# Mirrored attention offsets written by a transpose, one score subtraction for two sequences, and routing scores from logit differences

## What was changed

The mirror matrix is widened from 112 to 128 columns (a permutation of the 128 rows; its new columns copy slot 0 into slot 8, which VectorE then overwrites) and the product with it becomes a transpose. The subtraction of the maxima of two sequences becomes one instruction. The separate comparison of logits with their maximum is dropped: the score is worked out from `ld`, the differences that are made anyway, with a table `below` made once.

```diff
-    MIR = (HALF - 1) * H
+    MIR = HALF * H
...
-        rank, hit, score = (route(64 + 32 * i).rearrange("p (k e) -> p k e", k=G) for i in range(3))
+        rank, below, score = (route(64 + 32 * i).rearrange("p (k e) -> p k e", k=G) for i in range(3))
...
                     turn(ps_e[:, k, 0:HALF, :].rearrange("p o h -> p (o h)"), st)
-                    last = mm(ps_e[:, k, HALF + 1:H, :].rearrange("p o h -> p (o h)"), st, mirror[:, :], start=True, stop=True)
+                    last = mm(ps_e[:, k, HALF:H, :].rearrange("p o h -> p (o h)"), st, mirror[:, :], is_transpose=True, start=True, stop=True)
...
                 if g:
                     pe.wait_ge(s_z_rows, g)
-                    pe.wait_ge(s_hit_ps, g)
+                    pe.wait_ge(s_ld_sb, g)
...
             then(v.memset(start_mask, 1.0))
+            ts(below, iota_e[:, :, :], -float(2 * NE), None, ALU.add)
...
                 ks = slice(2 * half, 2 * half + 2)
-                for k in (2 * half, 2 * half + 1):
-                    last = tt(ps_e[:, k, :, :], ps_e[:, k, :, :], mx[:, k, :].unsqueeze(1).to_broadcast([P, H, H]), ALU.subtract)
-                last.then_inc(s_sub_ps, 1)
+                tt(ps_e[:, ks, :, :], ps_e[:, ks, :, :], mx[:, ks, :].unsqueeze(2).to_broadcast([P, 2, H, H]),
+                   ALU.subtract).then_inc(s_sub_ps, 1)
...
                 tt(ld[:, :, :], logits, most, ALU.subtract).then_inc(s_ld_sb, 1)
-                tt(hit, logits, most, ALU.is_equal).then_inc(s_hit_ps, 1)
 
             def route_score(g):
-                dve.wait_ge(s_hit_ps, g + 1)
-                v.scalar_tensor_tensor(score, hit, -float(2 * NE), iota_e[:, :, :], ALU.mult, ALU.add).then_inc(s_rscore_ps, 1)
+                dve.wait_ge(s_ld_sb, g + 1)
+                v.scalar_tensor_tensor(score, ld[:, :, :], 0.0, below, ALU.is_equal, ALU.mult).then_inc(s_rscore_ps, 1)
...
-    mirror = np.zeros((H // 2, H, H // 2 - 1, H), np.float32)
-    for f in range(H // 2 + 1, H):
+
+    mirror = np.zeros((H // 2, H, H // 2, H), np.float32)
+    for f in range(H // 2, H):
         for h in range(H):
-            mirror[H - f, (h + f) % H, f - H // 2 - 1, h] = 1.0
+            mirror[(H - f) % (H // 2), (h + f) % H if f > H // 2 else h, f - H // 2, h] = 1.0
```

More of the change, by code:

```diff
@@ L230, in adaln_attn_ffn @@
         s_lsum_sb = sem("lsum_sb")
-        s_hit_ps = sem("hit_ps")
         s_rscore_ps = sem("rscore_ps")
```

## The program it belongs to

```python
x = x + attn(cond(x, cond_512))          # states: s_t = decay * s_(t-1) + h_t
kx = modulated_linear(x, s, k_...).reshape(B, N, H, D)        # H = 16, D = 8
scores = einsum('bnhd,bnjd->bnhj', kx, kx) / sqrt(D)
A = softmax(scores, axis=-1)
z = modulated_linear(einsum('bnhj,bnjd->bnhd', A, kx).reshape(B, N, F), s, o_...)
logits = z_flat @ gate_w
p = softmax(logits); e = argmax(p); w = p[e]
out = x + w * (gelu(z_flat @ w1[e] + b1[e]) @ w2[e] + b2[e])
```

## Where the time went without the edit

| | |
|---|---|
| median of 3 runs | 297.45 us |
| profiled execution, its time | 299.51 us |
| profiled execution, span | 297.8 us |
| TensorE matmul busy | 258.3 us (87%) |
| VectorE busy | 211.3 us (71%) |
| ScalarE busy | 185.2 us (62%) |
| GpSimd busy | 167.1 us (56%) |
| mean granted TensorE clock | 0.961 |

### One profiled run, no edit

The page is one execution under the profiler, slowest core; times in us unless marked ns, Lnnn a source line. Parts: engine busy times, 40 slices in busy tenths (PEclk is TensorE's granted clock), DMA queues, the critical chain, the costliest instruction groups (busy, mean ns, idle before and its releaser), DMA issues.

```text
span 297.8 us, 6422 instructions
## 1 busy us (share of the span) xinstructions
PE 258.3 (87%) x1845; PEld 219.7 (74%) x1846; DVE 211.3 (71%) x469; ACT 185.2 (62%) x509; POOL 167.1 (56%) x121
## 2 busy tenths in 40 slices
PE   4988797999999999999999891997679999999950
PEld 4533667778778788788787781987578989999940
DVE  1531299697997997989979999736726667676640
ACT  1648247587686585875855623559536788888820
POOL 4001809539269498598695992746723445445550
PEclk9999799999999999999999997899959999999995
DMA  6941010010100200301002002213454333444300
GB/s 173 414 187 35 0 37 1 3 35 0 37 0 3 106 2 20 106 2 53 21 0 73 1 18 70 69 67 110 161 132 101 99 88 95 104 104 98 84 17 0
DMA packets 17290, 20.32 MB, mean 68 GB/s; under 512 B 2983, under 2 KB 14187, under 8 KB 17009
## 3 DMA queue, kind: packets, MB, share of 16 engines
q1 hardware_dynamic: 14256, 13.31, 16.5%
q0 software_dynamic: 2784, 6.33, 6.0%
q10 hardware_dynamic: 224, 0.37, 0.4%
HBM read 12.48 MB, written 7.97 MB: 69 GB/s over the span
## 4 chain that ended last, share of the span: by engine, by line
POOL 33%; PE 31%; issue 21%; SPq 4%; ACT 3%; DMA 3%; DVE 2%; POOLq 1%; ACTq 1%
POOL qk L390 14%; POOL av L407 10%; PE ps_e L586 7%; PE bank L575 7%; POOL expert_rows L416 6%; PE bank L453 4%; PE bank L462 3%; PE bank L586 3%; PE ps_e L575 3%; DMA zin<-expert_rows 2%; POOL qk L398 2%; SPq L311 1%; PE bank L481 1%; SPq L274 1%; DMA expert_rows<-rows,pos 1%
## 5 line engine op out<-in xcount | busy, mean ns | idle before, releaser
L390 POOL TENSOR_TENSOR qk<-kext 128x1792 f32<-128x1792 f32 x16 | 55.1, 3446 | 24.7 <-ACT kext L756 24.7
L453 PE MATMUL bank<-identg,av 128*128 128x128 f32 x512 | 61.4, 277 | 4.0 <-POOL av L407 4.0
L453 PEld LDWEIGHTS bank<-identg,av 128*128 128x128 f32 x512 | 57.7, 142 | 9.5 <-POOL av L407 5.7
L423 POOL DMA_INDIRECT out_dram<-x2s,oid x39 | 38.4, 983 | 41.6 <-DVE x2s L1162 40.4
L407 POOL TENSOR_TENSOR av<-e,kext 128x2048 f32<-128x2048 f32 x8 | 34.5, 4309 | 43.5 <-ACT e L780 43.5
L1022 DVE TENSOR_TENSOR av<-ps_e,kext 128x2048 f32<-128x2048 f32 x24 | 54.8, 2283 | 0.2 <-ACT ps_e L774 0.2
L416 POOL DMA_INDIRECT expert_rows<-rows,pos x32 | 31.1, 973 | 12.6 <-issue 8.2
L453 PEld LDWEIGHTS bank<-identg,qk 128*128 128x128 f32 x256 | 30.3, 147 | 6.1 <-issue 4.2
L453 PE MATMUL bank<-identg,qk 128*128 128x128 f32 x256 | 32.5, 283 | 0.9 <-POOL qk L390 0.9
L586 PE MATMUL ps_e<-w2s,qk 128*128 x208 | 30.1, 291 | 1.4 <-ACT qk L834 0.8
L575 PE MATMUL bank<-zt,w1t 128*128 128x128 f32 x208 | 28.5, 281 | 1.5 <-ACT zt L824 1.5
(11 more groups left out here) (165 smaller groups left out, 514.3 us busy)
## 6 DMA issues: line engine op xcount, KB each, us to landing
rest<-expert_rows SPq DMA_DIRECT2D x39, 65.0 KB, 1.9
zin<-expert_rows SPq DMA_DIRECT2D x39, 64.0 KB
w1s<-in_w_dram SPq DMA_DIRECT2D x1, 2048.0 KB, 7.8
w2s<-in_w_dram SPq DMA_DIRECT2D x1, 2048.0 KB, 12.2
x_in<-in_xT_dram SPq DMA_DIRECT2D x7, 256.0 KB, 2.8
expert_rows<-tail SPq DMA_DIRECT2D x9, 129.0 KB, 3.0
out_dram<-x2s,oid POOLq DMA_INDIRECT x39
b2s<-in_b_dram SPq DMA_DIRECT2D x1, 512.0 KB, 13.0
```

What stands on the lines that cost most here:

```text
L390: gp.tensor_tensor(dst, q, qo, ALU.mult).then_inc(s_qk_sb, 1)
L423: gp.indirect_dma_start(out_rows, bass.IndirectOffsetOnAxis(ap=oid[u][:, 0:1], axis=0), orow[u], None, bounds_check=T - 1, oob_is_err=Fals ...
L453: return mm(dst, src, ident, is_transpose=True, start=start, stop=stop)
```

## On the chip

Change in run time: -1.0%.

| | before | after |
|---|---|---|
| median | 297.45 us (5 runs, 296.39 to 298.78) | 294.44 us (5 runs, 293.82 to 296.60) |
| ratio, 95% interval | | 0.9896 [0.9864, 0.9929] |
| profiled execution, its time / span | 299.51 / 297.8 us | 296.60 / 294.9 us |
| busy PE, DVE, ACT, POOL | 258.3, 211.3, 185.2, 167.1 us | 255.8, 209.6, 185.4, 167.1 us |
| mean granted TensorE clock | 0.961 | 0.965 |

A forecast was written before the change was run, and what follows sets the result against it. The prediction took a closed loop through VectorE, ScalarE, GpSimd and TensorE to bound the group stages; 297.45 - 1.4 (transposes) - 1.1 (subtractions) = 294.95 us, perhaps a little less. It predicted 294.9 us, range 293.2 to 297.2.

The forecast's parts named there:

- The stage is a closed loop through several engines, not a full engine.: Eight group stages, each 20.0 us: VectorE, ScalarE, GpSimd and TensorE wait on each other in turn; shortening any member shortens the stage.
- The mirror transposes are worth 0.2 us per stage, in the first half only.: Score transposes: a half ends about 0.2 us earlier, counting in first halves, not second; seven times 0.2, 1.4 us.
- The merged subtraction saves 0.07 us at each of 16 places.: VectorE's subtractions: the pair spans 0.76 us, one 128x512 instruction 0.69 us; 16 savings, all on the loop, 1.1 us.
- The dropped comparison is worth nothing.: Routing steps before the scan, where VectorE idles 1.10 us for ScalarE: 0.1 us spared per group, worth nothing.
- TensorE's spared 0.4 us per stage might count fully.: Group stages: total a little below 294.95 us if this spared time counts fully, TensorE being busy 19.37 of 20 us.
- The sum.: Whole kernel: 297.45 us less 1.4 us for transposes and 1.1 us for subtractions gives 294.95 us.
- The way to the other side: Group stages: slower new instructions and worse VectorE-GpSimd meetings cost some 0.5 us per stage, 301 us; over 1% slower: 0.06.

## Review

### Why the prediction was right, and where a term was off

The main cause of the measured 3.0 us (297.45 to 294.44 us, ratio 0.9896 [0.9864, 0.9929]) is that a group stage became 0.31 us shorter, 19.96 to 19.65 us, by two things on the loop that binds it: the score transposes of a group's first half (two of its four sequences) end 0.2 us earlier, and each pair of subtractions is one instruction. A stage is the time from one of GpSimd's products of weights and values to the next; it repeats once for each group of sequences. With only these two parts of the change the kernel took 294.58 us (against 297.94 us of the kernel before in the same set, ratio 0.9899) and its stage 19.64 us.

- *The stage is a closed loop through several engines, not a full engine.* Right. TensorE was busy 19.4 of 20 us, and as many passes were spared in the second half as in the first; with the second half's alone the stage stayed at 19.97 us, with the first half's alone it fell to 19.78 us. The runs test only these two joints of the loop and the subtractions; that it also passes through ScalarE's exponential, GpSimd's product, the hidden product and the scan is read from the waits in the trace.
- *The mirror transposes are worth 0.2 us per stage, in the first half only.* Right: 0.19 us with both halves, 0.18 us with the first alone. There VectorE stood idle 0.22 us for TensorE right behind its division; in the second half VectorE comes from its own 2.28 us product, after TensorE is done. In the trace the mirror product with two pairs of weight load and matmul became one pair, and the step from its start to the next matmul went from 0.21 to 0.11 us, a factor of two. The Trainium skill, "TensorE: Matmul & The Clock Gate", Terms, calls the transpose mode four times faster for FP32; this trace shows half of that factor.
- *The merged subtraction saves 0.07 us at each of 16 places.* A little too large: alone it took 0.11 us off a stage where 0.14 was put, 0.8 us in all instead of 1.1. A pair of 0.43 us instructions had the next VectorE instruction start 0.67 us behind its own start, the one of 0.70 us 0.61 us: 0.06 us saved and not 0.07. From the first half's subtraction to the second half's the way went from 5.19 to 5.13 us, the full 0.06 us. From the second half's subtraction to the start of GpSimd's product it also fell by 0.06 us (1.26 to 1.20 us), but 0.02 us were lost again between that product and the next division (11.22 to 11.24 us). The pair spans only 0.76 us because the two overlap, so what one instruction saves is read from that span and not from the sum of the durations. By the Trainium skill, "VectorE: DVE Perf Modes", The TRN2 errata, a float32 tensor_tensor add of N elements takes (N+151)/0.96 ns; an estimate worked out from it is 424 ns for 256 and 691 ns for 512. The traces agree for single instructions (428 and 699 ns), but the difference of 2 x 424 - 691 = 157 ns, by the same estimate, is more than twice the 0.06 us found.
- *The dropped comparison is worth nothing.* Right: alone it left the stage at 19.97 us and the median unmoved (ratio 1.0012 [0.9978, 1.0045]), while the idle time ahead of the scan of states grew from 1.10 to 1.22 us.
- *TensorE's spared 0.4 us per stage might count fully.* It did not: without the second half's transposes, and so with half of the spared time, the stage was 19.64 us where the whole change has 19.65 us.
- *The sum.* 1.4 + 1.1 = 2.5 us was forecast up to the end of the group stages, and 2.46 us stood there in the trace after (GpSimd's last product started at 184.72 instead of 187.18 us). That they agree so closely is partly luck: the seven stages between the first and the last of these products gave 2.04 us, and 0.42 us were gained ahead of the first, 0.09 us of it before any edited instruction of the group steps ran. The median fell by 3.0 us, with an interval of 2.1 to 4.0 us in which the forecast 2.5 us lies, so the 0.5 us between are not resolved. Parts that the edit does not touch move by more than that from trace to trace: TensorE's clock rose 1.8 us behind the start of GpSimd's last product before and 4.1 us behind it after, which gave back 1.1 us, and the expert tiles, with the same code, took 84.3 instead of 85.9 us. Neither follows the length of the stage in the eight traces: with the second half's transposes alone (stage 19.97 us) the clock rose latest of all, 4.8 us, and with the two deciding parts alone (19.64 us) the expert tiles took 85.4 us.
- *The way to the other side*, a merged instruction or wider transposes slower than their like, did not come. The 128x512 subtraction with its two-step broadcast took 0.70 us, and a mirror transpose 0.27 us like any other.

### What to carry to other kernels

Where a stage is a loop over several engines, look for the wait that ends last on the loop, not for the fullest engine. Here 0.2 us spared ahead of such a wait was worth 0.2 us in every stage, and the same 0.2 us one half later was worth nothing. Two short instructions on one engine are to be priced by the distance from the first one's start to the next instruction's start, since their ends overlap. When a change is worth less than the spread of whole executions, measure the period of the repeated stage between two marks in the trace, and let the medians only confirm it. A comparison of two traces stretch by stretch needs a look at stretches that the edit leaves alone: here one of these differed by 1.6 us.

### What the runs showed of the hardware

- The first group's 16 summing transposes took 1.97 us in four of the eight traces and 3.55 to 3.60 us in the other four, of the same code, with a granted clock of 1.00 or near 0.58 in that stretch. TensorE had just been idle 1.31 us, done one product, and been idle 0.61 us. That is 1.6 us of an execution, more than half of what the change brought.
- Behind 5.2 to 5.4 us of idle time of TensorE the drain ran partly at the lower clock in both traces. How long it lasted behind the start of GpSimd's last product, 1.8 us (before) or 4.1 us (after), goes with the way to the last division, 10.87 or 12.00 us; the other six traces fit in between or beyond in the same order, up to 4.8 and 12.31 us.
- A float32 0/1 product of 128x112 cost TensorE 0.21 us from matmul to matmul, and its transpose form with 128 columns 0.11 us, at the same clock (1.00).
